# A fused attention and mixture-of-experts layer: the token pages in two sets, with the experts of the first set beside the last routing

**Trace summary.** How to read it: one execution, slowest core, us unless ns; L and a number is a source line. 1 busy time by engine, 2 the same in 40 slices (tenths; PEclk the granted TensorE clock), 3 DMA queues, 4 the chain that set the end, 5 groups by cost and what they waited for, 6 DMA issues and landing times.

```text
span 2198.5 us, 33316 instructions
## 1 busy us (share of the span) xinstructions
PE 1390.4 (63%) x10342; PEld 695.6 (32%) x10342; DVE 1189.3 (54%) x4186; ACT 757.6 (34%) x1599; POOL 1144.7 (52%) x1190
## 2 busy tenths in 40 slices
PE   3668777877877787778778843677776677700000
PEld 1123333323323332333333321455554455500000
DVE  3656766776677667667766436333333333333333
ACT  0034434444434443444444511222444454400000
POOL 1101155555445555554565666000777777777776
PEclk9987867787777777687877856888889888755555
DMA  4594544454454545454444313899999999922222
GB/s 136 173 288 120 150 134 126 143 145 125 140 153 134 144 128 158 122 149 145 136 137 124 105 64 84 281 294 293 334 328 326 333 333 326 328 61 58 60 59 54
DMA packets 291644, 380.99 MB, mean 173 GB/s; under 512 B 46457, under 2 KB 175627, under 8 KB 291340
## 3 DMA queue, kind: packets, MB, share of 16 engines
q1 hardware_dynamic: 234508, 267.65, 40.9%
q0 software_dynamic: 32768, 67.17, 10.1%
q10 hardware_dynamic: 24192, 44.05, 5.4%
HBM read 218.52 MB, written 160.18 MB: 172 GB/s over the span
## 4 chain that ended last, share of the span: by engine, by line
PE 26%; DVE 20%; POOL 18%; DMA 14%; SPq 10%; issue 10%; ACT 2%; POOLq 0%; DVEq 0%; ACTq 0%
POOL vh L1392 14%; DVE masked L554 7%; SPq L1286 5%; PE bank L693 4%; DMA prob<-pages 4%; PE bank L544 4%; DMA km<-k_stacks 3%; PE bank L424 3%; SPq L479 2%; POOL pages L769 2%; DMA k_stacks<-k_part 2%; PE bank L630 2%; PE bank L868 2%; PE bank L490 1%; DMA pages<-h,pos_s 1%
## 5 line engine op out<-in xcount | busy, mean ns | idle before, releaser
L1392 POOL DMA_INDIRECT vh<-results,pos_all x512 | 502.9, 982 | 318.9 <-DMA results<-v_ext 164.3
L554 DVE CUSTOM_DVE_ANT_0 masked<-bank,cb_all 128x512 bf16<-128x512 f32 (+3 forms) x1024 | 444.7, 485 | 287.4 <-PE bank L544 285.4
L769 POOL DMA_INDIRECT pages<-h,pos_s x512 | 505.3, 987 | 164.5 <-issue 164.2
L657 ACT ACTIVATE prob<-bank 128x512 f32<-128x512 f32 x640 | 347.5, 597 | 419.3 <-PE bank L642 413.1
L544 PE MATMUL bank<-km,qm 64*128 64x512 bf16 (+3 forms) x1024 | 210.0, 362 | 170.2 <-DVE rmax L554 107.3
L1402 DVE TENSOR_TENSOR vh<-vh,wts_all 128x1024 f32<-128x1024 f32 x64 | 78.9, 1232 | 402.7 <-DMA vh<-results,pos_all 402.7
L693 PE MATMUL bank<-prob,v_ext 128*32 128x512 f32 (+3 forms) x2048 | 238.6, 549 | 2.0 <-ACT prob L657 2.0
L1310 PE MATMUL bank<-c_all,prob 128*128 128x128 f32 x672 | 135.2, 334 | 153.1 <-DMA prob<-pages 152.4
L630 PE MATMUL bank<-qe,ke 64*128 64x512 bf16 (+3 forms) x1024 | 163.6, 350 | 38.4 <-ACT prob L657 32.0
L544 PEld LDWEIGHTS bank<-km,qm 64*128 64x128 bf16 x1024 | 50.4, 99 | 330.7 <-DVE rmax L554 189.8
L1310 PEld LDWEIGHTS bank<-c_all,prob 128*128 128x128 f32 x672 | 86.7, 166 | 197.1 <-DMA prob<-pages 185.9
(11 more groups left out here) (187 smaller groups left out, 1858.6 us busy)
## 6 DMA issues: line engine op xcount, KB each, us to landing
prob<-wexp SPq DMA_DIRECT2D x672, 96.0 KB
pages<-free_rows SPq DMA_DIRECT2D x42, 1024.0 KB, 7.3
prob<-pages SPq DMA_DIRECT2D x168, 256.0 KB, 4.7
results<-v_ext ACTq DMA_DIRECT2D x168, 256.0 KB
qm<-q_stacks SPq DMA_DIRECT2D x64, 256.0 KB, 3.7
km<-k_stacks SPq DMA_DIRECT2D x64, 256.0 KB, 4.7
qe<-q_stacks SPq DMA_DIRECT2D x64, 256.0 KB, 4.2
ke<-k_stacks SPq DMA_DIRECT2D x64, 256.0 KB, 4.9
```

The costliest lines, as they stand in the source:

```text
L554: last = e.tensor_tensor_reduce(out=masked[:, g % 2, c0:c0 + (i + 1) * P], in0=MX[g % 2][:, c0:c0 + (i + 1) * P], in1=mask_w[:, S - (i + 1 ...
L657: e.activation(prob[:, slot, :], ST[g % 3][:, :], ACT.Exp, scale=SCALE).then_inc(s_exa, 1)
L769: e.indirect_dma_start(out=pages, in_=h2[:, t, :], in_offset=None, out_offset=bass.IndirectOffsetOnAxis(ap=pos_s[:, t * TOPK + k:t * TOPK ...
L1392: e.indirect_dma_start(out=y8[:, i, k, :], out_offset=None, in_=results[0:ready * 4 * GRP * P, :], in_offset=bass.IndirectOffsetOnAxis(ap= ...
```

**Timings so far.**

| | before |
|---|---|
| time, median of 3 (lowest to highest) | 2197.46 us (2195.54 to 2198.11) |
| the profiled execution: its own time / its span | 2200.3 / 2198.5 us |
| busy PE / PEld / DVE / ACT / POOL | 63 / 32 / 54 / 34 / 52 % of the span |
| mean granted TensorE clock | 0.756 of full speed |
| chain that ended last, largest shares | PE 26%, DVE 20%, POOL 18% (gathers 14%), DMA 14% |

**Computes.**

```python
mod = (silu(c) @ wmod).reshape(16, 6, 1, 128)             # shift, scale and gate, twice
h = layernorm(x) * (1 + ca) + sa
x = x + ga * attention(h)                                 # 16 heads of 8, RoPE, causal softmax, projection
h = layernorm(x) * (1 + cb) + sb
# mixture of experts, each token goes to 8 of 160 experts
logits = h @ router_w.T + expert_bias
top_w, top_idx = top_k(sigmoid(logits), 8)
top_w = 2.5 * top_w / (sum(top_w) + 1e-9)
routed = sum over the 8 experts e of top_w[e] * (silu(h @ w_gate[e].T) @ w_down[e].T)   # 128 -> 64 -> 128
shared = silu(h @ w_gate_shared.T) @ w_down_shared.T
x = x + gb * (routed + shared)
```

**Modification.** The pages are laid out in two sets, sequences 0 to 13 (608 pages) and 14 to 15 (224 pages). Each set starts with one page for each of the 160 experts, so there are 832 pages in 208 groups where there were 672 in 168; paging starts anew at sequence 14 (`restart`), and 14 more fills of zeros are issued in the turns. A table is made for each set: the first in turn 15, the second while groups run. Groups of first pages load their weights from fixed addresses in one DMA, not in four by the table. The last routing, the last two sequences' scatters, the shared expert and the first 30 groups now stand merged in one part (`tail`); the rows of the first set are loaded once its scatters are done, those of the second once all are. The groups up to 30 and the shared expert use fewer PSUM banks than before; after them the groups alternate between two sets of banks again. The store schedule of the output (`PUTS`) and the place of `spread_rows` shift. The diff, cut to its core (the old `table` stands in the kernel above; moves of buffers in SBUF are left out):

```diff
@@ -27,10 +27,14 @@
 NT = S // P
 H, HD = 16, 8
 NE, TOPK, INTER = 160, 8, 64
-NPAGE = NE + NB * S * TOPK // P
 GRP = 4
-NGRP = NPAGE // GRP
-PCOL = -(-NPAGE // P)
+LATE = 14
+SPAN = S * TOPK // P
+NPAGE1 = NE + LATE * SPAN
+NPAGE = 2 * NE + NB * SPAN
+NGRP1, NGRP = NPAGE1 // GRP, NPAGE // GRP
+PCOL1 = -(-LATE * SPAN // P)
+PCOL = PCOL1 - (-(NB - LATE) * SPAN // P)
 SLOTS = 8
 MAXROW = 48
...
@@ -349,8 +351,18 @@
 
 
         ZG = 4
-        Z0 = (NE // GRP + S * TOPK // P // GRP) // ZG
-        ZN = S * TOPK // P // GRP // ZG
+        ZN = SPAN // GRP // ZG
+        Z0 = NE // GRP // ZG + ZN
+        Z1 = NPAGE1 // GRP // ZG
+        Z2 = (NPAGE - NPAGE1) // GRP // ZG
+        def second(n):
+            return Z2 * min(n, LATE) // LATE
+        def zeros(n):
+            return Z0 + ZN * n + second(n) if n < LATE else Z1 + Z2
 
         def clear(e, z):
             dst = pages[bass.ds(z * (ZG * GRP * P), ZG * GRP * P), :].rearrange("(b p r) c -> p b (r c)", b=ZG, p=P)
@@ -361,7 +373,9 @@
             return [{"sp": lambda e, z=z: [e.wait_ge(s_set, SETDONE), clear(e, z)]} for z in range(Z0)]
 
         def clears(n):
-            return [{"sp": lambda e, z=z: clear(e, n * ZN + (Z0 - ZN + z))} for z in range(ZN)]
+            own = range(Z0 + ZN * (n - 1), Z0 + ZN * n) if n < LATE else range(0)
+            return [{"sp": lambda e, z=z: clear(e, z)}
+                    for z in [*own, *range(Z1 + second(n - 1), Z1 + second(n))]]
 
 
...
@@ -765,12 +779,16 @@
             if t == 0 and k == 0:
                 post_d.wait(e, "pos_s", n)
                 post_a.wait(e, "h2", n)
-                wait(e, s_zfill, 16 * (Z0 + ZN * n))
+                wait(e, s_zfill, 16 * zeros(n))
             e.indirect_dma_start(
                 out=pages, in_=h2[:, t, :], in_offset=None,
                 out_offset=bass.IndirectOffsetOnAxis(ap=pos_s[:, t * TOPK + k:t * TOPK + k + 1], axis=0),
             ).then_inc(s_scat, 16)
 
...
@@ -955,12 +973,24 @@
                                                            op0=ALU.is_gt, op1=ALU.mult)),
                 ("open", lambda e: e.tensor_tensor(rows[:, then, 1, :], rows[:, now, 1, :], curd[:, :], ALU.add)))
 
+            def restart(e):
+                D_.wait(e, "open", n - 1)
+                e.wait_ge(s_ends, 16 * n)
+                e.memset(fill[:, :], 0.0).then_inc(s_new, 1)
+                e.memset(endp[:, then, :], float(NPAGE1 + NE)).then_inc(s_new, 1)
+                e.tensor_scalar(rows[:, now, 1, :], iota_e[0:1, :], float(P), float((NPAGE1 + 1) * P), ALU.mult, ALU.add) \
+                 .then_inc(s_new, 1)
+                e.wait_ge(s_new, 3)
             def page_op(e, k):
                 name, f = paging[k]
                 if k == 0:
                     P_.wait(e, "cnt", n)
                     if n == 0:
                         e.wait_ge(s_set, SETDONE)
+                    if n == LATE:
+                        restart(e)
                 elif name != "filled":
                     D_.wait(e, paging[k - 1][0], n)
                 if name == "endp":
@@ -980,12 +1010,10 @@
                 D_.wait(e, "place1", n - 1)
                 A_.done(e.activation(page_bc[:, :, :].rearrange("p a k -> p (a k)"), MB[:, 0:2 * NE],
                                      ACT.Identity), "bc")
-            def ends_store(e):
-                D_.wait(e, "endp", n)
-                e.dma_start(ends_d[:, bass.ds(n * NE, NE)], endp[:, now, :]).then_inc(s_ends, 16)
             for k in range(0, len(paging), 3):
                 steps.append({"dve": lambda e, k=k: [page_op(e, kk) for kk in range(k, min(k + 3, len(paging)))]})
-            steps.append({"pe": spread, "act": spread_keep, "sp": ends_store})
+            steps.append({"pe": spread, "act": spread_keep, "sp": lambda e: ends_store(e, n)} if n < NB - 1 else
+                         {"pe": spread, "act": spread_keep})
 
...
@@ shared()
-        SH_UP, SH_DOWN = bank[0:2], [bank[2:4], [bank[4], bank[6]]]
+        SH_UP, SH_DOWN = bank[5], [bank[6], bank[5]]
-                        e.wait_ge(s_fina, NB)
+                        e.wait_ge(s_on, 4 * NB)
+                        e.wait_ge(s_tabd[0], TABDONE[0])
-                    wait(e, s_sha, m - 1)
+                    wait(e, s_shx, 2 * m)
-                        last = e.matmul(SH_UP[b][64 * half:64 * half + 64, :], col["wgs"], vh[:, 2 * m + half, :],
+                        last = e.matmul(SH_UP[64 * half:64 * half + 64, :], col["wgs"], vh[:, 2 * m + half, :],
-                    e.activation(hs[b][:, :], SH_UP[b][:, :], ACT.Silu).then_inc(s_sha, 1)
+                    e.activation(hs[b][:, :], SH_UP[:, :], ACT.Silu).then_inc(s_sha, 1)
+                        e.wait_ge(s_tabd[0], TABDONE[0])
-                    wait(e, s_shx, 2 * (m - 1))
-                            last = e.matmul(SH_DOWN[b][half][:, t * D:(t + 1) * D], hs[b][rows_, t * P:(t + 1) * P],
+                            last = e.matmul(SH_DOWN[half][:, t * D:(t + 1) * D], hs[b][rows_, t * P:(t + 1) * P],
-                                        SH_DOWN[b][half][:, :].rearrange("p (t d) -> p t d", d=D), ALU.add) \
+                                        SH_DOWN[half][:, :].rearrange("p (t d) -> p t d", d=D), ALU.add) \
-            return [up_steps[0]] + [st for m in range(1, NB // 2) for st in (up_steps[m], down_steps[m - 1])] \
-                + [down_steps[-1]]
+            return [st for m in range(NB // 2) for st in (up_steps[m], down_steps[m])]
...
@@ -1189,7 +1217,7 @@
                 streams.append((first_clears()[(0, 1, 5)[i + 2]:(1, 5, Z0)[i + 2]], 0.2, 0.9))
                 if i > -2:
                     streams.append((x_loads(2, 4) if i == -1 else x_loads(4, 9) + x_loads(9, NB), 0.1, 0.6))
-            elif i < NB:
+            elif i <= LATE:
                 streams.append((clears(i), 0.3, 0.7))
             if -2 < i < NB - 2:
                 streams.append(([{"sp": lambda e: plain_rows(e, i + 2)}], 0.05, 0.05))
@@ -1198,6 +1226,7 @@
                 streams.append((max_loads(i + 2, (0, 1)), 0.93, 0.96))
             if i == NB - 1:
                 streams.append(([gate_step(q) for q in range(4)], 0.05, 0.6))
+                streams.append((table(0), 0.55, 0.9))
             if 2 <= i <= NB:
                 streams.append((post(i - 2)[HALF:], 0.0, 0.46, 0.6))
             if 1 <= i < NB:
@@ -1209,12 +1238,11 @@
             return merge(*streams)
 
 
-        small = sb("small", [P, 4, PCOL])
-        tab = part["q"][0:1, :, :].rearrange("p a t -> p (a t)").bitcast(I32)[:, 0:PCOL * P]
+        small = sb("small", [P, 3, PCOL])
+        tab = ke[0:1, 1, :, :].rearrange("p a t -> p (a t)").bitcast(I32)
         table_i = sb("table_i", [P, PCOL], I32)
+        ends_bc = shelf[:, :, :].rearrange("p a t -> p (a t)").bitcast(F32)
         arena = prob[:, :, :].rearrange("p a b -> p (a b)")
-        ends_bc = arena[:, 0:NB * NE]
-        ends_junk = arena[:, NB * NE:4 * NB * NE].bitcast(BF16).rearrange("p (c e) -> p c e", c=PCOL)
         w_in = arena[:, 0:DEEP * GRP * WROW].rearrange("p (g j w) -> p g j w", g=DEEP, j=GRP)
         x_in = arena[:, DEEP * GRP * WROW:DEEP * GRP * (WROW + D)].rearrange("p (g q c) -> p g q c", g=DEEP, q=GRP)
...
@@ -1228,68 +1256,124 @@
         s_T, s_XT, s_G, s_H, s_Y, s_YD, s_YA = (sem(n) for n in ("s_T", "s_XT", "s_G", "s_H", "s_Y", "s_YD", "s_YA"))
 
         LAST = NB - 1
...
-        table = [
...
+        SETS = ((0, LATE, 0, PCOL1), (LATE, NB, PCOL1, PCOL))
+        TABDONE = [2 * (last - first) + 2 for _, _, first, last in SETS]
+        def table(k):
+            n0, n1, c0, c1 = SETS[k]
+            ends, done = ends_bc[:, n0 * NE:n1 * NE], s_tabd[k]
+            if k == 0:
+                ends_junk, last_junk = work[:, 3:6, :], work[:, 2, :]
+            else:
+                ends_junk, last_junk = work[:, 0:1, :], work[:, 1, :]
+            ends_junk = ends_junk.rearrange("p a t -> p (a t)").bitcast(BF16)[:, 0:(n1 - n0) * NE]
+            last_junk = last_junk.bitcast(BF16).rearrange("p (c n) -> p c n", n=2 * NB)[:, :, 0:n1 - n0]
+            def load(e):
+                if k == 0:
+                    e.wait_ge(s_mxd, NB * 4 * UNITS)
+                    e.wait_ge(s_rest, 32 * NB)
+                    for w in "qk":
+                        e.wait_ge(s_store[w], 16 * 6 * NB)
+                else:
+                    ends_store(e, NB - 1)
+                e.wait_ge(s_ends, 16 * n1)
+                e.dma_start(ends, ends_d[0, n0 * NE:n1 * NE].partition_broadcast(P)).then_inc(s_tab[k], 16)
+            def count(e, c):
+                if c == c0:
+                    e.wait_ge(s_tab[k], 16)
+                    if k == 0:
+                        pre_a.wait(e, "k_2", NB - 1)
+                        pre_g.wait(e, "k_3", NB - 1)
+                    else:
+                        e.wait_ge(s_gbp, 4)
+                wait(e, done, 2 * (c - c0))
+                e.tensor_scalar(ends_junk, ends, page_no[:, c:c + 1], 0.0, ALU.is_le, ALU.add,
```

(173 more changed lines are left out.)

1 line of the change is left out of this document (removed).

**Forecast.** The prediction took the time as the first gather's start plus about 658 us of gathers. Group 0 91 us earlier less 35 us gains 56 us: 2197.5 - 56 + 6 = 2147 us, between 2112 and 2182.

**Effect.** New time over old: 0.9666, so faster.

| | before | after |
|---|---|---|
| time, median (lowest to highest), 10 runs each | 2194.62 us (2185.61 to 2199.93) | 2120.45 us (2111.08 to 2128.20) |
| ratio, with its 95% interval | 1 | 0.9666 (0.9640 to 0.9692) |
| the profiled execution: its time / its span | 2200.3 / 2198.5 us | 2128.6 / 2126.8 us |
| mean granted TensorE clock | 0.756 | 0.785 |

A forecast was written before the change was run, and what follows sets the result against it.

The forecast's parts named there:

- The end is the first gather plus a fixed row of gathers: Kernel's end: 512 indirect gathers on POOL, 1.29 us apart, waiting only at the beginning; time is first gather plus about 658 us.
- Group 0 starts when attention ends, near 1290 us: Start of expert groups: 1279 us plus some 10 us for weights and first rows, about 1290 us, 91 us earlier.
- what the forecast held to delay group 0 in the kernel before: Between attention's end near 1279 us and group 0 at 1381.0 us: all scatters and the page table come first.
- The company in the queues: Group 0 to first gather: last routing, shared expert, 64 scatters on the same in-order queues, single banks; 35 us charged.
- TensorE at half clock: Group 0 to first gather: about half clock granted in the old kernel's slice from 1319 us, within the 35 us.
- The step that failed: Group 0 to first gather: the old kernel's 151 us for 48 groups, 3.1 us each, kept as the base.
- Forty added groups cost little: Groups 168 to 208, 128 us more, end near 1990 us, before the last two sequences' gathers are due at 2054 us.
- The 6 us charged for fills and gathers together: Fourteen more 1 MB zero fills during attention and longer overlap of gathers with full DMA queues: 6 us added.
- The slower case: Last groups at 4.2 us each outlast the gathers: group 207 at 2170 us, time about 2260 us; chance of slower 0.05.

**Why the prediction was right in direction, and where its size was off.**

The forecast was 2147 us, inside a range of 2112 to 2182 us; measured were 2120 us, so the forecast gave about two thirds of the gain (50 of 73 us). The main cause of the gain was the one forecast: the expert groups no longer wait for the last routing and the scatters of the last two sequences, so the row of gathers that sets the end begins earlier. With the groups put back behind the routing and all else of the change kept, the time was 0.9898 of that before, where the change as a whole gives 0.9666: the place of the groups is worth 0.0232, 51 us of the 73 us. A second cause that the forecast did not have accounts for the other 22 us or so: the weights of the first 40 groups come in one load from a fixed address instead of four by the table. Added alone to the kernel before it gave 0.9867 (21 to 37 us).

Point by point:

- **The end is the first gather plus a fixed row of gathers.** Forecast 658 us for the row; it took 667 us, and 653 to 667 us in the six experiments. Right.
- **Group 0 starts when attention ends, near 1290 us.** It was turned at 1290.2 us. Right, and closely so: the queue that asks for its rows waited 1.1 us for the scatters of the first 14 sequences. Less right is what the forecast held to delay group 0 in the kernel before, the scatters and the page table. There the chain of waits runs from the table to 32 weight loads, 17.4 us of issue, and then to the rows, and the scatters are not on it. With single fixed loads in the kernel before, the rows were asked for 4.0 us after the start of the last scatter, not 9.9 us.
- **The company in the queues (last routing, shared expert, scatters, single banks) charged with 35 us.** The 48 groups up to the first gather took 161.1 us beside that company and 126.5 us without it: 34.6 us, of them 20 us for the shared expert (141.0 us with it left out). That the two sizes agree is in part luck. The forecast laid its 35 us on the old, slow loads; 34.6 us is the price beside the new, cheap ones. With four fixed loads to a group the stretch was 165.4 us beside the company and 138.3 us without it, 27 us. One of the reasons was wrong too: the forecast counted on TensorE at half clock, as the old kernel had from 1300 to 1350 us. With the groups beside the routing TensorE was busy for 40 of those 50 us, not 17, and was granted 0.93, mostly its upper level of 2.4 GHz.
- **The step that failed: "from there to the first gather the old kernel took 151 us (48 groups, 3.1 us each)", taken over unchanged for the new kernel.** The pace of 3.1 us was that of the queue that issued the loads (SP): per group four weight loads (1.9 us) and the rows (0.5 us), and once in four groups a read of the table (0.97 to 1.76 us). Of the 151 us it waited only 9 us for other engines. The change removes three of these issues and the read for the first 40 groups, and the same 48 groups took 125.4 us once that alone was changed: 25 us less, and the loads ahead of group 0 another 6 us. The forecast gave this part of the change no term. The page had a sign of it, the issue of weight loads with 5% of the chain of waits, and between 1390 and 1500 us it has 24% of that chain.
- **Forty added groups cost little.** Leaving out all 56 groups of the second set gave 0.9657 against 0.9666: nothing that can be told. Right. The added zero fills do not show either: attention's last matmuls against the values start at 1274.8 us, 3.7 us earlier than before. They are ten and not 14, by the two pages (52 issues of `pages<-free_rows` against 42): 160 more pages, 16 to a fill. The 6 us charged for fills and gathers together were, if anything, the longer row of gathers (9 us in the two profiles), which is within the spread of such profiles.
- **The slower case, groups of 4.2 us that outlast the gathers.** It did not come: the groups took 3.25 us each ((1963.9 - 1290.2) / 207). By its own figures group 207 would have come near 1290 + 208 x 4.2 = 2164 us, not 2170, which changes nothing.

In the forecast's own sum, 91 us earlier at group 0 less 35 us makes 56 us, and the change against its copy with the groups behind the routing shows 55.8 us (1507.1 to 1451.3). What lacked was the 25 us of the cheaper loads: 91 - 35 + 25 = 81 us, the 80.9 us by which the first gather moved. But this is one order in which to take two parts that overlap. One load in place of four (both from fixed addresses) took 12 us off the 48 groups when they stood alone and 4 us when they stood beside the company, because there SP waits for TensorE in any case (72 us of the 161). The old loads beside the company were not run; with four fixed loads the stretch was 165.4 us there, not the 151 + 35 = 186 us of the forecast. So the old pace and the company did not add as the forecast had it.

**What to carry to other kernels.**

Before a stretch is moved and its old duration kept, ask what sets its pace, and whether the same change touches just that; the time of the issuing queue counts, not only that of the engines. Two parts of a change can hide each other: 25 us saved and 35 us added looked like a stretch that grew by 10 us, and only the kernel with the old order showed the two. And what two parts are worth need not add: where a queue already waits for something else, cheaper issues save little. Where the last stage is a row of equal operations that waits only at its start, what counts is when the first may start; a quarter more groups in the shadow of that row (208 for 168) cost nothing measurable.

**What the runs showed of the hardware.**

A busy DMA share does not say that the DMA engines move what they can. In the kernel before they were at a share of 0.94 with 296 GB/s from 1440 to 1460 us; with single 384 KB loads the same engines moved 377 GB/s at a share of 1.07 from 1440 to 1460 us, in the same work. The queue that issued the loads of 96 KB had hardly a pause (9 us of waiting in 151 us): an issue takes 333 ns at a register address (median) and the next follows 0.52 us after it, so four need 1.9 us, while one of 384 KB takes 384 ns. From fixed addresses four of them still took 1.9 us. Part of the difference lies in the engines themselves: per full share they moved 315 GB/s before (296 / 0.94) and 352 GB/s after (377 / 1.07), and the runs do not tell why.

The Trainium skill, page "DMA: Bandwidth & Descriptors", section "Rules for kernel authors", says to coalesce many small transfers into a large one, and puts the sizes that are mostly overhead under 64 KB. The first half agrees with these runs. The loads here were 96 KB, above that line, and going from four to one still took 12 us off 48 groups (138.3 to 126.5 us). With four the issuing queue waited 13 us of the 138, with one 37 us of the 126, so its time for each issue was the main limit; what the DMA engines themselves spend on four loads in place of one was not measured apart.
